# Second-stage weights of a table-lookup network: landing in their final slots, split by VectorE, with half-table stores issued by GpSimd

### What is the reference?

```python
t = tanh(relu(x_not @ Wn1 + bn1) @ Wn2 + bn2)          # fields 2, 3
iv = field_vectors.at[:, not_idx, :].set(t)
def pair_fuse(pairs, W1, b1, W2, b2):                   # W1 is 2048 x 1024
    v = concatenate([iv[:, pairs[:, 0]], iv[:, pairs[:, 1]]], axis=-1)
    return relu(v @ W1 + b1) @ W2 + b2
and_out = pair_fuse([[0, 1], [2, 3]], Wa1, ba1, Wa2, ba2)
or_out = pair_fuse([[4, 5]], Wo1, bo1, Wo2, bo2)
z = (and_out.sum(axis=1) + or_out.sum(axis=1) + iv[:, 6] + iv[:, 7]) / 5
h = maximum(concatenate([z, dense_ctx], axis=1) @ W_top1 + b_top1, 0)
y = maximum(h @ W_top2 + b_top2, 0) @ W_top3
```

### Which lines change?

The half weights' slots are reassigned, and each half weight's layout becomes the one in which it lands. Of each set only some operands (B11 and T2; in the first set B11, T1 and T4) still go through the ring. The others land directly in the low-part area of their own slot, as soon as the old set's product that reads that slot is done; ScalarE rounds the high part from there and VectorE overwrites the raw values with the low part in place. GpSimd makes no low parts any more; it issues the stores of the half tables instead of SyncE. The order of the work on SyncE, ScalarE and VectorE around each unit and each change of sets is new, x operands are made further ahead, and the two places of the not stage's x are swapped, so that `x_ring` is free one unit earlier. The matmuls, their number and their shapes (512 columns, now read as four runs of 128) stay.

```diff
 RAW_PLACES = 4
 NOT_BLOCKS = 2 * KB
-SET_BLOCKS = 2 * PRODUCTS
-FIRST_TOP = NOT_BLOCKS + SETS * SET_BLOCKS
+RING_OPERANDS = [(W_B11, W_T1, W_T4), (W_B11, W_T2), (W_B11, W_T2), (W_B11, W_T2)]
+RING_BLOCKS = [(s, o, h) for s in range(SETS) for o in RING_OPERANDS[s] for h in range(2)]
+RING_AT = {block: NOT_BLOCKS + n for n, block in enumerate(RING_BLOCKS)}
+FIRST_TOP = NOT_BLOCKS + len(RING_BLOCKS)
+RING_SET = [RING_AT[s, W_B11, 0] for s in range(SETS)] + [FIRST_TOP]
 ALL_BLOCKS = FIRST_TOP + M1
+PLACED_AT = {block: n for n, block in enumerate((s, o, h) for s in range(SETS) for o in range(PRODUCTS) for h in range(2)
+                                                if o not in RING_OPERANDS[s])}
+PLACED_AT_ONCE = 10
 X_PLACES = 11
 FOLD_UNITS = 2 * (H // FOLD_COLS)
 FOLD_GROUPS = 2 * FOLD_UNITS
-
...
-        SLOT_OF = [4, 5, 6, 0, 1, 2, 3]
+        SLOT_OF = [4, 0, 1, 2, 3, 5, 6]
+        raw_slots = [slab.place(f"w_slot{i}_raw", [P, 2 * H], 4 * (i if i < 4 else i - 1) * BLOCK + 2 * BLOCK)
+                     for i in (0, 1, 2, 3, 5, 6)]
...
         def half_weights(o):
             at = slots[SLOT_OF[o]]
-            return [at[:, i * 2 * H:(i + 1) * 2 * H].rearrange("p (k c) -> p k c", k=HALF_KB) for i in range(2)]
+            return [at[:, i * 2 * H:(i + 1) * 2 * H].rearrange("p (b k c) -> p b k c", b=4, k=HALF_KB) for i in range(2)]
 
         def x_places(first, last):
             return wide(x_ring[:, first:last, :].rearrange("p a c -> p (a c)"))
 
-        not_x = [[wide(slots[5][:]), wide(slots[6][:])], [x_places(3, 7), x_places(7, 11)]]
+        def raw_half_weights(o, h):
+
+            return raw_slots[o - 1][:, h * H:(h + 1) * H]
+
+        not_x = [[x_places(3, 7), x_places(7, 11)], [wide(slots[5][:]), wide(slots[6][:])]]
...
             engine.wait_ge(w_split[n % RAW_PLACES], n // RAW_PLACES + 1)
+
+        def wait_weights(engine, s, o):
+            for h in range(2):
+                if (s, o, h) in RING_AT:
+                    wait_block(engine, RING_AT[s, o, h])
+                else:
+                    engine.wait_ge(placed_split, PLACED_AT[s, o, h] + 1)
+
+        def weights_source(s, o, h):
+            if o in (W_B11, W_B21, W_B22):
...
+                def load_placed(s, o):
+
+                    if s:
+                        sp.wait_ge(products, PRODUCTS * LAST_UNIT[s - 1] + o + 1)
+                    else:
+                        sp.wait_ge(not_products, min(NOT_GROUPS - KB + 2 * (SLOT_OF[o] + 1), NOT_GROUPS))
+                    for h in range(2):
+                        wait_sums(sp, s, o, h)
+                        dst = raw_half_weights(o, h)
+                        if o in (W_B11, W_B21, W_B22):
+                            dst = quarter(dst)
+                        sp.dma_start(dst, weights_source(s, o, h)).then_inc(
+                            placed_landed[PLACED_AT[s, o, h] % PLACED_AT_ONCE], 16)
...
-                def store(u, result):
-                    unit = HALF_UNITS[u]
-                    place = PLACE[u][result]
-                    side, tile = {"C11": (0, 0), "C12": (1, 0), "C21": (0, 1), "C22": (1, 1)}[result]
-                    at = unit.k * COLS + tile * ROWS
-                    sp.wait_ge(done[result], u + 1)
-                    sp.dma_start(half[unit.field][at:at + ROWS, side * WIDE:(side + 1) * WIDE],
-                                 out_ring[0:ROWS, place, :]).then_inc(half_stored[place], 16)
-
...
-                for n in range(NOT_BLOCKS + RAW_PLACES, NOT_BLOCKS + SET_BLOCKS):
+                for n in range(NOT_BLOCKS + RAW_PLACES, RING_SET[1]):
                     load_block(n)
                 load_unit(1)
+                for o in (W_T2, W_B21, W_T3, W_B22):
+                    load_placed(0, o)
                 for u in range(UNITS):
                     s = HALF_UNITS[u].weights
-                    first = set_block(s + 1, 0, 0)
                     changes = u == LAST_UNIT[s] and s + 1 < SETS
+                    changed = u == FIRST_UNIT[s] and s > 0
                     if u == FIRST_UNIT[s] + 2:
-                        for n in range(first, first + RAW_PLACES):
+                        for n in range(RING_SET[s + 1], RING_SET[s + 1] + RAW_PLACES):
                             load_block(n)
+                    if u == LAST_UNIT[0] + 1:
+
+                        sp.wait_ge(done["C12"], LAST_UNIT[0] + 1)
+                        sp.dma_start(bias_row[:], t["ba1"].partition_broadcast(P)).then_inc(bias_landed, 16)
                     if changes:
-                        load_block(first + 4)
-                        load_block(first + 5)
-                    store(u, "C11")
+                        load_placed(s + 1, W_B21)
+                    if not changed:
+                        load_unit(u + 2)
                     if changes:
-                        for i in range(6, 10):
-                            load_block(first + i)
-                    load_unit(u + 2)
-                    store(u, "C22")
+                        load_placed(s + 1, W_T3)
+                        load_placed(s + 1, W_T1)
                     if changes:
-                        load_block(first + 10)
-                        load_block(first + 11)
-                    store(u, "C21")
+                        load_placed(s + 1, W_T4)
                     if changes:
-                        load_block(first + 12)
-                        load_block(first + 13)
-                    store(u, "C12")
-                    if u == LAST_UNIT[0]:
-
-                        sp.dma_start(bias_row[:], t["ba1"].partition_broadcast(P)).then_inc(bias_landed, 16)
+                        load_placed(s + 1, W_B22)
+                    if changed:
+                        load_unit(u + 2)
...
-                for n in range(NOT_BLOCKS, FIRST_TOP):
-                    if split_on_pool(n):
-                        weights_lo(pool, n)
-
+                def store(u, result):
+                    unit = HALF_UNITS[u]
+                    place = PLACE[u][result]
+                    side, tile = {"C11": (0, 0), "C12": (1, 0), "C21": (0, 1), "C22": (1, 1)}[result]
+                    at = unit.k * COLS + tile * ROWS
+                    pool.wait_ge(done[result], u + 1)
+                    pool.dma_start(half[unit.field][at:at + ROWS, side * WIDE:(side + 1) * WIDE],
+                                 out_ring[0:ROWS, place, :]).then_inc(half_stored[place], 16)
+
+                for u in range(UNITS):
+                    store(u, "C11")
+                    store(u, "C22")
+                    store(u, "C21")
+                    store(u, "C12")
...
@@ -658,7 +699,7 @@
                         act.wait_ge(products, i - X_PLACES + 1)
                     elif i >= 3:
 
-                        act.wait_ge(not_products, NOT_GROUPS)
+                        act.wait_ge(not_products, NOT_GROUPS - KB)
...
                 def set_weights_hi(s, o):
 
-                    if s:
-                        act.wait_ge(products, PRODUCTS * LAST_UNIT[s - 1] + o + 1)
-                    elif o == W_B11:
-                        act.wait_ge(sums_stored, 64 * 2 * SETS)
-                    elif o <= W_B21:
-                        act.wait_ge(not_products, NOT_GROUPS - KB)
-                    else:
-                        act.wait_ge(not_products, NOT_GROUPS - KB + 2 * (o - W_B21))
                     for h in range(2):
-                        weights_hi(set_block(s, o, h))
+                        if (s, o, h) in RING_AT:
+                            if s:
+                                act.wait_ge(products, PRODUCTS * LAST_UNIT[s - 1] + o + 1)
+                            elif o == W_B11:
+                                act.wait_ge(sums_stored, 64 * 2 * SETS)
+                            else:
+                                act.wait_ge(not_products, NOT_GROUPS)
+                            weights_hi(RING_AT[s, o, h])
+                        else:
+                            at = PLACED_AT[s, o, h]
+                            act.wait_ge(placed_landed[at % PLACED_AT_ONCE], 16 * (at // PLACED_AT_ONCE + 1))
+                            act.activation(half_parts(o, h)[0], quarter(raw_half_weights(o, h)), ACT.Copy).then_inc(placed_rounded, 1)
...
+                def half_weights_lo(s, o, h):
+                    if (s, o, h) in RING_AT:
+                        weights_lo(dve, RING_AT[s, o, h])
+                    else:
+                        hi, lo = half_parts(o, h)
+                        dve.wait_ge(placed_rounded, PLACED_AT[s, o, h] + 1)
+                        dve.tensor_tensor(lo, quarter(raw_half_weights(o, h)), hi, ALU.subtract).then_inc(placed_split, 1)
+
                 def set_weights_lo(s, o):
-                    for h in range(2):
-                        if not split_on_pool(set_block(s, o, h)):
-                            weights_lo(dve, set_block(s, o, h))
+                    half_weights_lo(s, o, 0)
+                    half_weights_lo(s, o, 1)
...
```

(172 more changed lines are left out.)

60 lines of the change are left out of this document (22 added, 38 removed).

### What did one profiled run look like?

One profiled execution on the slowest core, in us unless ns is written; L12 is line 12 of the kernel. 1 busy time (PEld: TensorE's weight loads), 2 busy tenths in 40 slices (PEclk: granted clock), 3 DMA queues, 4 the chain that ended last, 5 costly groups with the idle time before them and its releaser, 6 DMA issues.

```text
span 1579.9 us, 16092 instructions
## 1 busy us (share of the span) xinstructions
PE 1466.9 (93%) x6416; PEld 1170.7 (74%) x6416; DVE 705.0 (45%) x841; ACT 355.4 (22%) x544; POOL 337.2 (21%) x255
## 2 busy tenths in 40 slices
PE   6999999999979959949999959999999999999998
PEld 5888888888857747737777747777787778776775
DVE  4411241113235575565655665554445534535350
ACT  3111131112331232231111242222012221212221
POOL 2544654000000040040000130000104434425230
PEclk9999999999989989989999989999999999999999
DMA  8777577333324353352423344333525665646440
GB/s 325 244 259 248 180 262 295 113 102 120 133 78 146 116 194 129 136 187 81 146 94 104 124 165 156 107 105 105 197 106 175 194 196 181 207 148 232 144 160 2
DMA packets 88431, 252.52 MB, mean 160 GB/s; under 512 B 7944, under 2 KB 28552, under 8 KB 87328
## 3 DMA queue, kind: packets, MB, share of 16 engines
q1 hardware_dynamic: 38512, 129.67, 23.5%
q0 software_dynamic: 27648, 100.68, 19.2%
q10 hardware_dynamic: 22192, 21.10, 4.1%
HBM read 184.45 MB, written 66.96 MB: 159 GB/s over the span
## 4 chain that ended last, share of the span: by engine, by line
PE 74%; DMA 11%; DVE 10%; issue 3%; ACT 1%; POOL 1%; SPq 0%; POOLq 0%; ACTq 0%; DVEq 0%
PE bank L1113 23%; PE bank L1115 23%; PE bank L1114 23%; PE bank L1231 3%; DMA x_new<-x_pieces_in 2%; DVE x_ring L857 2%; DMA w_raw<-w_blocks_in 2%; DMA x_new<-tanh_t 2%; DMA half<-out_ring 2%; DMA looked1b<-half,ids_now 2%; PE bank L1266 1%; DVE w_slot L400 1%; DMA w_raw<-sums_t 1%; DVE x_new L846 1%; DVE out_ring L900 1%
## 5 line engine op out<-in xcount | busy, mean ns | idle before, releaser
L1113 PE MATMUL bank<-w_slot,x_ring 128*125 128x512 f32 (+1 forms) x940 | 376.5, 401 | 81.2 <-DVE out_ring L873 38.4
L1114 PE MATMUL bank<-w_slot,x_ring 128*125 128x512 f32 (+1 forms) x940 | 374.4, 398 | 0.0
L1115 PE MATMUL bank<-w_slot,x_ring 128*125 128x512 f32 (+1 forms) x940 | 372.9, 397 | 0.0
L1113 PEld LDWEIGHTS bank<-w_slot,x_ring 128*125 128x125 f32 (+1 forms) x940 | 176.9, 188 | 135.4 <-issue 79.3
L1113 PE MATMUL bank<-w_slot,w_slot 128*128 128x500 f32 (+2 forms) x520 | 205.3, 395 | 12.8 <-DVE w_slot L400 12.8
L1115 PEld LDWEIGHTS bank<-w_slot,x_ring 128*125 128x125 f32 (+1 forms) x940 | 176.8, 188 | 44.6
L1114 PEld LDWEIGHTS bank<-w_slot,x_ring 128*125 128x125 f32 (+1 forms) x940 | 176.7, 188 | 42.6
L1115 PE MATMUL bank<-w_slot,w_slot 128*128 128x500 f32 (+2 forms) x520 | 203.2, 391 | 0.0
L1113 PE MATMUL bank<-x_ring,w_slot 128*128 128x500 f32 (+1 forms) x512 | 203.1, 397 | 0.0
L1115 PE MATMUL bank<-x_ring,w_slot 128*128 128x500 f32 (+1 forms) x512 | 200.9, 392 | 0.0
L1114 PE MATMUL bank<-x_ring,w_slot 128*128 128x500 f32 (+1 forms) x512 | 200.6, 392 | 0.0
(11 more groups left out here) (96 smaller groups left out, 1320.6 us busy)
## 6 DMA issues: line engine op xcount, KB each, us to landing
half<-out_ring SPq DMA_DIRECT2D x116, 250.0 KB
x_new<-x_pieces_in SPq DMA_DIRECT2D x27, 1000.0 KB, 5.7
w_raw<-w_blocks_in SPq DMA_DIRECT2D x44, 512.0 KB, 8.5
w_part<-w_blocks_in POOLq DMA_DIRECT2D x32, 512.0 KB, 7.2
sums_t<-w_part POOLq DMA_DIRECT2D x32, 512.0 KB, 4.7
w_raw<-sums_t SPq DMA_DIRECT2D x32, 512.0 KB, 6.3
hidden_t<-out_ring ACTq DMA_DIRECT2D x40, 250.0 KB, 4.8
x_new<-hidden_t SPq DMA_DIRECT2D x10, 1000.0 KB, 5.4
```

The costliest lines, as they stand in the source:

```text
L1113: pe.matmul(out, s_hi, m_hi, start=start, stop=False, skip_group_check=goes_on)
L1114: pe.matmul(out, s_hi, m_lo, start=False, stop=False, skip_group_check=goes_on)
L1115: return pe.matmul(out, s_lo, m_hi, start=False, stop=stop, skip_group_check=goes_on)
```

### What were the times without the change?

| | |
|---|---|
| timed, median of three | 1571.38 us |
| the profiled execution, its own time | 1581.58 us |
| its span in the trace | 1579.9 us |
| TensorE busy (matmuls) | 1466.9 us, 93% |
| VectorE / ScalarE / GpSimd busy | 45% / 22% / 21% |
| half stage, from the waits and stretches | about 451 to 1110 us |
| TensorE idle ahead of the half products (line 1113, stationary `x_ring`) | 81.2 us |
| mean granted TensorE clock | 0.976 of full |

### What was expected?

Half stage bound by TensorE where weights do not change, by the arrival of weights where they do. Of nearly 88 us at stake 22 stay, so 66 us saved: 1505 us, range 1490 to 1535 us.

### Faster or slower?

The edit saved 3.6% of the run time.

The changed kernel takes 1518.03 us (median; 1509.75 to 1520.82), beside 1572.09 us of the old one: a ratio of 0.964, 95% interval 0.9594 to 0.9687, or 3.6% faster. The prediction was 1505 us, range 1490 to 1535 us.

A forecast was written before the change was run, and what follows sets the result against it.

The forecast's parts named there:

- The place of the loss: Half stage: 69.5 us lost at three changes of sets, about 10 at its start, about 8 elsewhere; nearly 88 us at stake.
- the ring's chain: At changes of sets, a load waits for a low part, which waits for a load; the change removes this.
- the loads' early start: Loads can start as each slot is free, six products (72 matmuls, 16.6 us) before the new product needs it.
- the biased first result: TensorE waited 38.4 us in 15 places for it; now ahead of the next unit's sums, its waits should nearly go.
- Low parts on VectorE: Seven more per change, about 8.5 us at 1.21 us each; 2.83 us beside GpSimd's own, so VectorE's sum hardly grows.
- Stores on GpSimd: Slower case: slow stores free result places late, 29 units wait 4 us each, 116 us, about 1621 us; chance of slower 0.04.
- What was left over: About 6 us at each change, a late weight holding up a result on VectorE, and 2 to 4 us at start and between.

### Why was the prediction right, and where it was wrong?

**The main cause.** In the old kernel the first result of a new weight set's first unit stood behind the rounding and splitting of the set's last weights, in the program order of the engine that makes this result: ScalarE at the first and third change of sets, VectorE at the second. TensorE cannot go on with the third product before the result has left its bank, and it stood idle for 13.95, 18.84 and 13.83 us. The old kernel's lines, ScalarE at the first change (L639 rounds weights, L685 is the result) and VectorE at the second (L400 splits weights, L846 begins the next unit's sums, L873 is the result), each with TensorE's wait:

```profile
586.76 1.06 ACT L639 ACTIVATE w_slot<-w_raw 128x1024 fp32r<-128x1024 f32 x1 [0.16 <-DMA w_raw<-w_blocks_in]
...
588.24 0.58 ACT L685 ACTIVATE out_ring<-bank 125x512 f32<-125x512 f32 x1
588.96 0.76 PE L1113 MATMUL bank<-w_slot,x_ring 128*125 128x512 f32 x1 [13.95 <-ACT out_ring L685]
...
705.53 1.22 DVE L400 TENSOR_TENSOR w_slot<-w_raw,w_slot 128x1024 fp32r<-128x1024 f32 x1 [3.27 <-ACT w_slot L639]
...
707.27 2.39 DVE L846 TENSOR_TENSOR x_new<-x_new 128x500 f32<-128x500 f32 x1
...
712.20 0.68 DVE L873 TENSOR_TENSOR out_ring<-bank,bias_row 125x512 f32<-125x512 f32 x1
713.02 0.76 PE L1113 MATMUL bank<-w_slot,x_ring 128*125 128x512 f32 x1 [18.84 <-DVE out_ring L873]
```

The change lets those two engines take each weight in the order in which it arrives, with the results between. With the old order at the changes put back into the changed kernel, and with it the ring of four raw places for all later sets, TensorE again waited 9.60, 11.84 and 9.62 us for these results, and the kernel took 1541.1 us; with the ring alone put back none of these waits was over 0.32 us, and it took 1517.7 us. Through the ring, the order at the changes is thus worth 23 of the 54 us.

Seen from the other side, with the ring, the stores and GpSimd's low parts as they had been and all else of the change kept, the kernel took 1540.3 us instead of 1572 us: 32 us. Of the 41.6 us by which the two traces differ, 23.0 us lie at the changes, 8.9 us in the ordinary units and 5.9 us at the start; operands made further ahead and the first set's landing were never undone alone, so what they give is not shown. Stores issued by GpSimd and low parts made by VectorE brought the next 23 us: with them too, but with all later sets' weights still in the ring, it took 1517.7 us. (By the ratios, 0.981 and 0.961, it is 31 us: the old kernel's median was 5 us higher beside the second of the two.) Landing the weights in their slots, the heading of the change, then added nothing: 1518.0 us. That is the worth of each part when it is added in this order; stores and low parts undone together, with the weights landing in their slots, were not run.

**The place of the loss: right.** The prediction read the loss from the number of matmuls in the stretches around the changes, 69.5 us there, about 10 us at the start and 8 us in ordinary units. Three units at a change took 14.8, 17.1 and 13.9 us less, 45.7 us (unrounded) of the 63.5 us by which the traces differ; the ordinary units gave 10.8 us and the start 5.9 us. Since the prediction took nearly all of the lost time as saved, whatever had caused it, the time could come out near without the right cause, and to that extent it was luck.

**Why the gaps were there: half of the cause at most.** The prediction put them down to the ring's chain, a load that waits for a low part that waits for a load, and counted the loads' early start as the gain. With the ring put back alone the last weight was rounded about 6 us later and the kernel lost nothing, because that weight is not needed before the seventh product. The ring costs only where results stand behind weights: with the old order at the changes the kernel took 1527.3 us, with the old order and the ring 1541.1 us. So early landing is worth 14 us with the old order and nothing with the new one, and the new order 9 us with early landing (by the time alone not clear of noise; the three changes took 15.9 us longer in the trace) and 23 us without: two cures for one wait. The prediction did name the biased first result and the next unit's sums ahead of it. The sums were 4.4 us of the wait at the second change, and at the start of the stage they held the result up until table rows had landed, for which they waited 4.75 us. But it did not see the weights in the same queue, nor that at the first and third change the wait, 27.8 us in the two, was for a result of ScalarE's.

**Low parts on VectorE: the reading was right, and the prediction gave it no credit.** The prediction held that VectorE's sum would hardly grow, as 1.21 us became 2.83 us while GpSimd made its own. With every second low part back on GpSimd, VectorE was busy for 45.15 us of the 60 us around a change, beside 43.30 us when it makes them all. The kernel took 1523.9 us beside 1518.0 us, and the three changes 12.3 us longer in the trace. In time alone the two intervals overlap (0.9626 to 0.9693 and 0.9594 to 0.9687), so the gain rests on the trace. The Trainium skill, "SBUF — State Buffer", section "Who interferes with whom", says that a VectorE instruction with two inputs in SBUF contends with a GpSimd instruction that reads SBUF; the trace agrees, as operand subtractions went from 668 to 1277 ns on average while results that read a PSUM bank stayed at 0.68 us.

**Stores on GpSimd: feared for the wrong side.** The prediction's way to a slower kernel was stores that take long when GpSimd issues them, 4 us for each of 29 units, a figure that it took from no row. They landed in 2.7 us (median), and an issue took 0.54 us on average. Back on SyncE they made a result wait 3.95 us for its place at a change, the three changes took 10.9 us longer in the trace, and the kernel 1526.3 us, with an interval (0.9644 to 0.9749) that overlaps the changed kernel's. How much of the 23 us is the stores' and how much the low parts' is therefore not settled; together they are clear of noise (ratios to the old kernel of 0.981 without both and 0.961 with both, the ring and the new order in either).

**What was left over: the size too small at one change, the reason wrong.** The prediction left 6 us at each change, to late weights that hold up a result. At the undisturbed pace of 0.230 us for a matmul the changes now lose 5.8, 10.8 and 6.6 us. No weight is in it for the most part: the longest wait at the second change, 5.7 us, is again for the biased first result, but one unit later, and what stands ahead of it on VectorE is the next unit's sums, which wait 5.07 us for the table rows to land. VectorE's timeline in the changed kernel:

```profile
679.88 0.68 DVE L962 TENSOR_TENSOR out_ring<-bank,out_ring 125x512 f32<-125x512 f32 x1
685.62 0.68 DVE L904 TENSOR_TENSOR x_new<-x_new 128x500 f32<-128x500 f32 x1 [5.07 <-DMA x_new<-x_pieces_in]
...
690.01 0.68 DVE L967 TENSOR_TENSOR out_ring<-bank,out_ring 125x512 f32<-125x512 f32 x1
...
691.80 0.68 DVE L931 TENSOR_TENSOR out_ring<-bank,bias_row 125x512 f32<-125x512 f32 x1
```

At the first and third change it is the same: TensorE's longest waits, 3.75 and 3.23 us, are for ScalarE's first result of the new set's second unit, behind operands whose rows ScalarE waits 9.29 and 9.81 us for. The rest of the 10.8 us goes with a lower clock: TensorE idles 7.06 us in the 60 us around the second change (60.00 less 52.94), and the 214 matmuls then take 0.247 us each instead of 0.230 us, with a mean granted clock of 0.94 of full. The same wait for table rows stands in the second unit of the stage, 4.95 us, so the start's first gap of 10.25 us was gone (0.39 us) and half of it came back one unit later.

**The 13 us between 1505 and 1518 us.** In the traces 63.5 us were saved where 66 us were forecast. The other 10 us are a slip of the sum: the loss was counted in a profiled execution of 1581.58 us and taken off a median of 1571.38 us. Where in the old kernel's executions those 10 us lie is open, as only one of them has a trace.

### What carries over to other kernels?

When an engine waits for a result, look at what stands ahead of that result in its own engine's program order, before asking why that thing was late: an order in which late data stand behind urgent results can make the lateness free. Undo the parts of a change one by one and in pairs; two cures for one wait look worthless or indispensable depending on which is tried first. And take a loss that was counted in a profiled execution off that execution's own time, not off the median.

### What did the runs show of the hardware that was not expected?

GpSimd subtractions of 1024 columns took 2.4 to 3.4 us each (those into the slots 2.72 us at the median) and made VectorE's subtractions with both inputs in SBUF nearly twice as long on average in the 60 us around a change (668 to 1277 ns), so that halving VectorE's weight work raised its busy time. Stores of 250 KB issued by GpSimd landed in 2.7 us (median) while VectorE was busy for 43.30 us of 60. The Trainium skill, "SBUF — State Buffer", section "SBUF: two separate sides", warns that VectorE instructions in a two-port mode keep GpSimd from writing its descriptors. In the half stage VectorE runs almost only additions and subtractions of two tensors, so the warning is hardly put to the test here: 115 of the 116 issues took 0.53 us. The one other, 1.57 us, came at the stage's end, where a CAST of 1.23 us on VectorE began during the issue and ended 0.12 us before it; a single case shows no rule.
